# First unit of a two-layer graph network: left projections lead, layer 0's linear weights are turned by VectorE

## The diff under test

It changes unit 0 (k = 0), what comes ahead of it, and the loads.

- TensorE no longer turns layer 0's linear weights. These are loaded in 32-row blocks, as layer 1's are, and VectorE turns them inside unit 0.
- The left weights of layer 0 are loaded in three row chunks, and each is split when it lands. TensorE begins unit 0 with `first_left`: the left projections of samples 0 and 1 (256 columns), chunk by chunk, then those of samples 2 and 3. `projection(3)`, `(4)`, `(5)` are then those by the right weights, and `values(0)` comes after `projection(4)`.
- ScalarE queues the loads of layer 1's left and right weights. In its order for unit 0, `v_high(2)` and `v_high(3)` stand behind the splits of these weights.
- GpSimd's program is the same: `v_low(0)`, `v_low(1)`, `v_low(2)`, both masks, `v_low(3)`.

```diff
@@ SyncE
             load_first_x(0)
-            load_w(0)
+            for c in range(KC):
+                load_first_left(c)
             load_first_x(1)
-            load_w(1)
+            load_first_right()
+            load_wlin_blocks(0)
             load_bias(0)
-            load_w(2)
             load_x(1)
             load_adj_blocks(0)
             load_adj(0)
-            load_wlin_blocks()
+            sp.wait_ge(dve_wlo, 9)
+            load_wlin_blocks(1)
             load_bias(1)
...
@@ TensorE
+                def first_left():
                     for c in range(KC):
-                        if c == 1:
+                        if c == 2:
                             for b in range(KC):
                                 x_transposes(b, 1)
                         pe.wait_ge(dve_tlo, c + 1)
                         pe.wait_ge(act_whi, c + 1)
-                        for q in range(2):
+                        for d in range(KC):
                             for part in (hT_hi, hT_lo):
-                                nc.tensor.matmul(ps_v[q][:, 0:H], part[0][:, c, q, :], wlin_hi[0][:, c, :],
+                                nc.tensor.matmul(ps_n[d][:, 0:256], w_hi[0][0][:, c, d * P:(d + 1) * P],
+                                                 part[0][:, c, 0:2, :],
                                                  start=c == 0 and part is hT_hi, stop=False)
                         pe.wait_ge(dve_wlo, c + 1)
+                        for d in range(KC):
+                            nc.tensor.matmul(ps_n[d][:, 0:256], w_lo[0][0][:, c, d * P:(d + 1) * P],
+                                             hT_hi[0][:, c, 0:2, :], start=False, stop=c == KC - 1)
+                    for d in range(KC):
+                        for c in range(KC):
+                            if d == 0:
+                                pe.wait_ge(dve_tlo, KC + c + 1)
+                            last = product3(ps_n[d][:, 256:512],
+                                            (w_hi[0][0][:, c, d * P:(d + 1) * P], w_lo[0][0][:, c, d * P:(d + 1) * P],
+                                             hT_hi[0][:, c, 2:4, :], hT_lo[0][:, c, 2:4, :]),
+                                            c == 0, c == KC - 1)
+                        last.then_inc(pe_n, 1)
...
                 if k == 0:
-                    first_values()
-                    projection(0)
+                    first_left()
+                    projection(3)
+                    projection(4)
+                    values(0)
+                    values(1)
+                    projection(5)
                     values(2)
@@ ScalarE
+            def load_second_w():
+                act.wait_ge(dve_wlo, 6)
+                nc.scalar.dma_start(c_sb[1][:, 0:KC, 0:H], w_left[1]...).then_inc(d_w[4], 16)
+                nc.scalar.dma_start(y_out[:, 0:KC, :], w_right[1]...).then_inc(d_w[5], 16)
...
                 if k == -1:
+                    x_high(0, 0)
+                    first_left_high(0)
+                    x_high(1, 0)
+                    x_high(2, 0)
+                    first_left_high(1)
+                    first_left_high(2)
+                    return
+                if k == 0:
                     for c in range(KC):
-                        x_high(c, 0)
+                        x_high(c, 1)
+                    for d in range(KC):
+                        first_right_high(d)
+                        n_high(d)
+                    load_second_w()
+                    n_high(3)
                     for c in range(KC):
                         wlin_hi_part(c)
+                    n_high(4)
+                    v_high(0)
+                    h_next(0)
+                    v_high(1)
+                    h_next(1)
+                    n_high(5)
+                    h_next(2)
+                    w_hi_parts(1, [c_sb[1][:, 0:KC, 0:H], y_out[:, 0:KC, :]])
+                    v_high(2)
+                    v_high(3)
+                    for c in range(KC):
+                        wlin1_mean(c)
+                    centre_bias()
                     return
@@ VectorE, unit 0
                 if k == 0:
-                    first_w_low(0, 0)
                     for c in range(KC):
                         x_low(c, 1)
+                    for d in range(KC):
+                        first_right_low(d)
+                        n_low(d)
+                    for c in range(KC):
+                        wlin_turn(0, c)
+                    n_low(3)
+                    for c in range(KC):
+                        wlin_lo_part(c)
+                    n_low(4)
                     dve.wait_ge(d_bias[0], 16)
+                    v_bias(0)
+                    x_turn(1, 0)
+                    v_bias(1)
+                    x_turn(1, 1)
+                    n_low(5)
+                    x_turn(1, 2)
+                    h_split(0)
+                    adj_turn()
+                    h_split(1)
+                    v_bias(2)
+                    h_split(2)
+                    v_bias(3)
+                    for c in range(KC):
+                        wlin_turn(1, c)
+                    return
```

More of the change, by code:

```diff
@@ L118, in gnn_resnorm_kernel @@
         t_bank = [ps_n[0], ps_c, ps_v[1]]
-        x_bank = [ps_n[2], ps_c, ps_n[1]]
-        wlin_bank = ps_u + [ps_n[0]]
+        x_bank = [ps_v[0], ps_c, ps_v[1]]
         def c_bank(q, k):
@@ L137, in gnn_resnorm_kernel @@
         d_w = [sem(f"d_w{i}") for i in range(3 * L - 1)] + [d_out]
+        d_wleft = [sem(f"d_wleft{c}") for c in range(KC)]
         d_bias = [sem(f"d_bias{l}") for l in range(L)]
@@ L144, in gnn_resnorm_kernel @@
         tri_ready = sem("tri_ready")
-        pe_w = sem("pe_w")
         act_whi = sem("act_whi")
@@ L225, in unit_of, with part_of @@
             return NU - 1 if g == NG - 1 else 2 * g + 2
+        def part_of(k, o):
+            return divmod(o, 2) if k else (o % KC, o // KC)
         def final_of(k):
@@ L322, in _, with load_first_right, load_first_left, load_wlin_blocks @@
         def _(sp):
[L323 to L331, removed]
+            def load_first_right():
+                sp.dma_start(y_out[:, 0:KC, :], w_right[0].rearrange("(p c) h -> p c h", p=P)).then_inc(d_w[2], 16)
+            def load_first_left(c):
+                sp.dma_start(c_sb[1][:, c, 0:H], w_left[0].rearrange("(p c) h -> p c h", p=P)[:, c, :])\
+                    .then_inc(d_wleft[c], 16)
+            def load_wlin_blocks(l):
                 to = x_res[:, 0:KC, :].rearrange("p q h -> p (q h)").rearrange("p (n f) -> p n f", f=96)
-                blocks = w_lin[1].rearrange("(n t) (a f) -> a t n f", t=32, a=A)
+                blocks = w_lin[l].rearrange("(n t) (a f) -> a t n f", t=32, a=A)
                 for a in range(A):
-                    sp.dma_start(to[32 * a:32 * a + 32], blocks[a]).then_inc(d_w[3], 16)
+                    sp.dma_start(to[32 * a:32 * a + 32], blocks[a]).then_inc(d_w[3 * l], 16)
             def load_x(g):
@@ L400, in _ @@
             sp.dma_start(b1_bc[:, :], ln_b[1:2].to_broadcast([P, H])).then_inc(d_small, 16)
[L402 to L405, removed]
             load_adj_blocks(1)
@@ L447, in product3 @@
                 return nc.tensor.matmul(dst, s_lo, m_hi, start=False, stop=last)
[L449 to L456, removed]
             def step(k):
@@ L467, in values @@
                             pe.wait_ge(dve_tlo, 3 * (k + 1) + c + 1)
-                        if k == 2 and q == 0:
-                            pe.wait_ge(dve_wlo, 12 + c)
+                        if k in (0, 2) and q == 0:
+                            pe.wait_ge(dve_wlo, (12 if k else 7) + c)
                         last = product3(ps_v[q % 2][:, 0:H],
@@ L474, in values @@
                     last.then_inc(pe_v, 1)
-                def first_values():
+                def first_left():
                     for c in range(KC):
-                        if c == 1:
+                        if c == 2:
                             for b in range(KC):
@@ L484, in first_values @@
                         pe.wait_ge(act_whi, c + 1)
-                        for q in range(2):
+                        for d in range(KC):
                             for part in (hT_hi, hT_lo):
-                                nc.tensor.matmul(ps_v[q][:, 0:H], part[0][:, c, q, :], wlin_hi[0][:, c, :],
+                                nc.tensor.matmul(ps_n[d][:, 0:256], w_hi[0][0][:, c, d * P:(d + 1) * P],
+                                                 part[0][:, c, 0:2, :],
                                                  start=c == 0 and part is hT_hi, stop=False)
                         pe.wait_ge(dve_wlo, c + 1)
[L490 to L494, removed]
+                        for d in range(KC):
[10 more added lines that the diff above has]
+                        last.then_inc(pe_n, 1)
                 def projection(o):
-                    ch, side = divmod(o, 2)
+                    ch, side = part_of(k, o)
                     if k == 0:
```

(131 more changed lines are left out.)

## The computation

```python
for l in range(L):                       # L = 2, H = 384, B = 64, S = 128
    m_left  = einsum('bsh,oh->bso', h, W_left[l])
    m_right = einsum('bsh,oh->bso', h, W_right[l])
    u_left  = einsum('bih,bjh->bij', h, m_left) / sqrt(H)
    u_right = einsum('bih,bjh->bij', h, m_right) / sqrt(H)
    u = u_left * adj_tri + u_left * diag_mask + u_right * swapaxes(adj_tri, 1, 2)
    e = exp(u) * adj
    attention = e / (sum(e, axis=2, keepdims=True) + 1e-10)
    ctx = matmul(attention, einsum('bsh,oh->bso', h, W_lin[l]) + b_lin[l])
    h = relu(_layer_norm(ctx, ln_a[l], ln_b[l]))
out = layernorm(x + h)
```

## The kernel as it stood

| what | value |
|---|---|
| time, median of 3 (lowest, highest) | 827.73 us (827.35, 829.67) |
| the profiled execution: its own time, span | 827.34 us, 825.5 us |
| busy share of the span: PE, DVE, ACT, POOL | 98%, 83%, 60%, 49% |
| all waits of TensorE in the trace | 1.1 us for VectorE, 0.5 us for the DMA of W_lin |
| starts of successive matmuls of 256, 384 and 512 columns lie apart | 0.12, 0.175, 0.23 us |
| chain that ended last | PE 98%, DMA 1% |

### One profiled run, no edit

One profiled execution on the slowest core, in us unless ns is written; L12 is line 12 of the kernel. 1 busy time (PEld: TensorE's weight loads), 2 busy tenths in 40 slices (PEclk: granted clock), 3 DMA queues, 4 the chain that ended last, 5 costly groups with the idle time before them and its releaser, 6 DMA issues.

```text
span 825.5 us, 13444 instructions
## 1 busy us (share of the span) xinstructions
PE 811.7 (98%) x4481; PEld 739.7 (90%) x4481; DVE 685.9 (83%) x1376; ACT 496.3 (60%) x899; POOL 408.0 (49%) x403
## 2 busy tenths in 40 slices
PE   9999999999999999999999999999999999999994
PEld 8998899998899998999988999988999989999883
DVE  6786688879888788897879888798887888978886
ACT  5665554757557475564756647575574755637567
POOL 2443464445646445474455645456464454744534
PEclk9999999999999999999999999999999999999997
DMA  8540403303242150422403233142421505123012
GB/s 231 144 104 9 81 14 77 103 21 83 78 90 90 28 129 24 91 90 49 130 11 80 90 76 104 23 83 76 91 90 29 128 23 128 40 48 119 1 39 76
DMA packets 127667, 62.35 MB, mean 76 GB/s; under 512 B 100592, under 2 KB 127344, under 8 KB 127600
## 3 DMA queue, kind: packets, MB, share of 16 engines
q1 hardware_dynamic: 127456, 61.31, 29.1%
q10 hardware_dynamic: 144, 0.20, 0.1%
HBM read 37.88 MB, written 12.58 MB: 61 GB/s over the span
## 4 chain that ended last, share of the span: by engine, by line
PE 98%; DMA 1%; ACT 0%; issue 0%; POOL 0%; POOLq 0%; SPq 0%; DVE 0%
PE ps_n L447 16%; PE ps_n L446 16%; PE ps_n L445 16%; PE ps_v L445 9%; PE ps_v L447 9%; PE ps_v L446 9%; PE ps_u L447 7%; PE ps_u L445 7%; PE ps_u L446 7%; PE ps_c L445 1%; PE ps_c L447 1%; PE ps_c L446 1%; DMA c_sb<-in_L_gnn_W_lin_dram 1%; PE ps_v L487 0%; ACT h_full L746 0%
## 5 line engine op out<-in xcount | busy, mean ns | idle before, releaser
L1473 POOL TENSOR_TENSOR v_lo<-vb,v_hi 128x384 fp32r<-128x384 f32 x127 | 132.3, 1042 | 154.4 <-ACT v_hi L716 154.4
L730 ACT ACTIVATE n_hi<-ps_n 128x512 fp32r<-128x512 f32 x192 | 114.3, 596 | 119.8 <-PE ps_n L447 119.7
L1050 DVE TENSOR_TENSOR n_lo<-ps_n,n_hi 128x512 fp32r<-128x512 f32 x192 | 131.0, 684 | 53.6 <-ACT n_hi L730 52.7
L445 PE MATMUL ps_v<-wlinT_hi,hT_hi 128*128 128x384 f32 x378 | 127.0, 336 | 0.0
L447 PE MATMUL ps_v<-wlinT_hi,hT_lo 128*128 128x384 f32 x378 | 126.8, 335 | 0.0
L446 PE MATMUL ps_v<-wlinT_lo,hT_hi 128*128 128x384 f32 x378 | 126.6, 335 | 0.0
L1486 POOL TENSOR_TENSOR std<-mv,half 128x4 f32<-128x4 f32 x31 | 38.2, 1231 | 163.2 <-DVE mv L1077 163.2
L447 PE MATMUL ps_n<-hT_hi,wL_lo 128*128 128x512 f32 x288 | 112.9, 392 | 0.0
L716 ACT ACTIVATE v_hi<-vb 128x384 fp32r<-128x384 f32 x128 | 66.6, 520 | 77.0 <-DVE vb L1037 76.7
L446 PE MATMUL ps_n<-hT_lo,wL_hi 128*128 128x512 f32 x288 | 112.6, 391 | 0.0
L447 PE MATMUL ps_n<-hT_hi,wR_lo 128*128 128x512 f32 x288 | 112.4, 390 | 0.0
(11 more groups left out here) (171 smaller groups left out, 1889.9 us busy)
## 6 DMA issues: line engine op xcount, KB each, us to landing
x_in<-in_x_dram SPq DMA_DIRECT2D x60, 192.0 KB, 4.0
out_dram<-y_out SPq DMA_DIRECT2D x15, 768.0 KB, 5.6
x_res<-in_x_dram SPq DMA_DIRECT2D x14, 768.0 KB, 5.1
h_full<-c_sb SPq DMA_DIRECT2D x224, 48.0 KB, 2.0
adjT<-in_adj_dram SPq DMA_DIRECT2D x64, 64.0 KB, 3.6
adj_in<-in_adj_dram SPq DMA_DIRECT2D x16, 256.0 KB, 2.9
x_in<-in_x_dram SPq DMA_DIRECT2D x2, 768.0 KB, 4.9
c_sb<-in_L_gnn_W_left_dram SPq DMA_DIRECT2D x2, 576.0 KB, 6.4
```

What stands on the lines that cost most here:

```text
L445: nc.tensor.matmul(dst, s_hi, m_hi, start=first, stop=False)
L730: nc.scalar.activation(n_hi[:, ch, :, side, :], ps_n[o % 3][:, :].rearrange("p (q i) -> p q i", q=G), ACT.Copy).then_inc(act_nhi, 1)
L1050: nc.vector.tensor_tensor(n_lo[:, ch, :, side, :], ps_n[o % 3][:, :].rearrange("p (q i) -> p q i", q=G), n_hi[:, ch, :, side, :].bitcast(F32),
L1473: nc.gpsimd.tensor_tensor(v_lo[n % 2][:, q, 0:H], vb[:, q % 2, :], v_hi[n % 2][:, q, 0:H].bitcast(F32), ALU.subtract)\
```

## Timing with the edit

Change in run time: +0.37%.

| | before | changed |
|---|---|---|
| median (lowest, highest), 8 runs each | 827.56 us (827.35, 829.67) | 830.87 us (829.19, 832.64) |
| the profiled execution: time, span | 827.34 us, 825.5 us | 830.86 us, 829.1 us |
| ratio to before, 95% interval | | 1.0037 (1.0027 to 1.0046) |

The changed kernel is slower by 3.3 us. The two traces differ by 3.6 us of span, and all of it lies ahead of 42 us.

The account below looks back on a forecast made before the run. The prediction took TensorE to bound the kernel. Its terms, -1.4 - 0.2 + 0.3 + 0.3 + 0.9 + 1.5 = +1.4 us (the -0.2 an issue gap gone before the first projection), gave 829.1 us, range 826.4 to 831.2.

Parts of the forecast that it names:

- upper end: Whole kernel: 831 us if the waits before values(0) and values(2) of unit 1 are both a microsecond longer than put.
- two waits: TensorE's waits before values(0) of unit 0, put at 0.9 us, and before values(2) of unit 1, some 1.5 us.
- best case: Whole kernel: both waits vanish because the splits and masks run ahead of the forecast's schedule; then 826.6 us.
- TensorE bounds the kernel: From the first product at 7.30 us a matmul is always in flight; earlier starts shorten the time one for one.
- The earlier start: First product in TensorE: needs a third of the W_lin bytes and one split, starts near 5.9 us, 1.4 us earlier.
- The costs in unit 0: Unit 0 on TensorE: +0.3 us for halved left projections, +0.3 us for chunk pace, +0.9 us waiting for linear weights.
- a start paced by the chunks of left weights: Start of unit 0: first chunks come at the pace of ScalarE's splits, +0.3 us.
- the wait for the linear weights: Unit 0, values(0): due near 17.2 us, last chunk near 19.4 us as VectorE turns W_lin late; overlapped, +0.9 us.
- The late masks: Unit 1: masks near 34.5 us instead of 27.4 us delay masking, v_bias(0) and values(2); some 1.5 us of TensorE.
- The step that failed: First units on TensorE: any new wait lengthens the time one for one, with no further charge behind it.

## Review

### Why the prediction was nearly right, and what it missed

**Main cause.** The changed kernel was slower by 3.3 us (ratio 1.0037) because ScalarE made the high part `v_high(2)` of unit 0 only after two 1.8 us splits of layer 1's weights. GpSimd held its low part ahead of the two masks, so the masks were ready at 34.45 us instead of 27.4 us, VectorE's first masking waited for them, and TensorE stood for 1.94 us before `values(2)` of unit 1, then, in the profiled execution, ran for some 3 us at half clock. With the masks put ahead on GpSimd, and nothing else altered, the kernel took 828.10 us, level with the kernel before (ratio 1.0002). With that one late high part put into the kernel before, it took 830.26 us (ratio 1.0031).

**What was forecast.** 829.1 us, most likely within 0.3% of before, with slower by over 0.3% given 14%. The time was 830.87 us, inside the range of 826.4 to 831.2 us, but 0.37% slower: the less likely side. That the range still held it is in part luck. Its upper end stood for two waits of a microsecond more each; they were 0.4 us longer together, and the rest was the clock, which the forecast did not reckon with. (Its best case, both waits gone, comes to 826.7 us by its own terms, not 826.6 us.)

**TensorE bounds the kernel, and what follows the first units is untouched: held.** Unit 0 and unit 1 hold all of the difference. From the start of `values(3)` of unit 1 on (37.96 us before, 41.58 us changed: 3.62 us) the traces keep their distance to the end (spans 825.5 and 829.1 us: 3.6 us).

**The earlier start: right, 1.2 us where 1.4 us was forecast.** The first product moved from 7.30 to 6.07 us. The split of the first weight chunk ran at 5.22 us, and TensorE's own turning of the samples, two 128-column matmuls 0.43 us apart instead of 0.23 us in this execution, held it a little.

**The costs in unit 0: right in sum.** These are 27 products done as two halves of 0.12 us instead of one of 0.23 us (0.3 us), a start paced by the chunks of left weights, and the wait for the linear weights: 0.69 us ahead of `values(0)` and some 0.2 us between its chunks, 0.9 us as forecast. Unit 1 began at 31.16 us where 31.1 us follows from the forecast's terms (31.20 us before). This is where the expected gain of the change went: the lead of 1.2 us was returned before unit 0 ended, most of it to a wait for the linear weights that VectorE now turns. With the masks put ahead and one VectorE operation moved out of that path the kernel took 827.79 us, still no measurable gain over before.

**The late masks: the mechanism was right, the size 0.4 us too small.** Every link was named ahead: the splits, `v_high(2)`, `v_low(2)`, the masks near 34.5 us (34.45 us measured), `v_bias(0)`, `values(2)`. The estimate was put at 1.5 us; the trace has 1.94 us. With one mask moved ahead the wait fell to 0.71 us, that is by 1.23 us for a mask of 1.29 us.

**The step that failed: a wait was priced at its own length.** The forecast took any new wait to lengthen the time one for one, and charged nothing behind it. `values(2)` and the projection after it took 41.58 - 36.23 = 5.35 us; before they took 37.96 - 34.32 = 3.64 us. These 1.7 us are the granted clock, 0.50 from 38 to 40 us after TensorE had stood, and 1.00 all through that part before. This term makes up the difference between forecast and result: 829.1 + 0.4 + 1.7 = 831.2 us, against 830.87 us measured. It belongs to the wait: with the wait taken away (both masks ahead on GpSimd) the half clock was gone too, and with a wait of 3.39 us put into the kernel before it came there, in the profiled executions. But it is not the price of every such wait. I estimate that a stretch of 3.4 us at half clock lowers an execution's mean granted clock by 0.002. Such a low mean (0.992 or 0.993) stands on record for five of the eight executions of the changed kernel, and for three of the seven of the kernel before with the late high part; there the three took 831.53 to 832.66 us, the other four (0.995 or 0.996) 829.47 to 830.26 us. With one mask ahead, where the profiled wait was 0.71 us, one of ten has it. Of the 28 executions of the kernel before that ran beside these, one has it as well (831.00 us, 0.993). What decides whether the clock falls after a given wait stays open: only one execution of each kernel has a trace.

### To carry to other kernels

When work is moved on one engine, follow the in-order queues of the others: an operation that nobody needs for long (a low part) can stand in front of one that the bounding engine needs soon (a mask), and the cheap cure is the order on the queue that is idle meanwhile. Price an idle stretch of a saturated TensorE as its length, and give a second case its price too: a stretch at half clock behind it, which cost 1.7 us here after 1.94 us of idling, in some executions and not in others. A lead at the start is worth only what the next dependency leaves of it; sum up the arrival times of every later operand before counting on it.

### What the runs showed of the hardware

- A single wait of 1.94 us in a TensorE stream that was dense before and after it was followed by some 3 us at half clock in the profiled execution. The same kernel's other executions differ: mean granted clocks of 0.992 or 0.993 in five of eight, 0.994 in three.
- In the first 6 us the rows' granted clock reads 1.00 in both traces, although the matmuls that turn the samples start 0.21 us apart in the changed kernel's and 0.12 us in that of the kernel before. The spacing shows a difference there that the clock column does not; its cause was not looked for.
- Two loads issued by ScalarE are not free for its other work: they kept it for 0.66 and 0.62 us in the changed kernel, and in the profiled execution with both masks ahead the second took 1.35 us, which made TensorE's gap ahead of `values(0)` 1.20 us instead of 0.69 us.
- With both put ahead, the masks took 1.80 and 1.87 us on GpSimd beside a busy VectorE whose work was in part subtractions of two SBUF operands (one of these took 1.47 us there instead of 0.85 us). In the changed kernel, while VectorE stood idle, they took 1.29 us. The Trainium skill, page "GPSIMD Engine Reference", section "1. Specifications", says that GpSimd shares its SBUF interfaces with VectorE and that they collide on VectorE instructions with two SBUF inputs; these rows agree. Whichever began second was the longer one: in the kernel before, a subtraction that began at 26.74 us took 1.34 us instead of 0.81 us beside a mask begun at 26.12 us, and that mask took 1.30 us.
